# The convolution's two copies move ahead of the last rounding in the first FFN

## The edit

The helper that did activation and rounding is cut in two. In step 7 ScalarE now issues both convolution copies between the two parts; before, they stood behind the rounding of step 7. No instruction is added, taken away or changed in size, and TensorE, VectorE, GpSimd and the DMA queues keep their programs.

```diff
     def activate(self, act, u, f):
+        self.activate_up(act, u, f)
+        self.hidden_hi(act, u, f)
+
+    def activate_up(self, act, u, f):
         act.wait_ge(self.s_up, self.nf * u + f + 1)
         self.nc.scalar.activation(self.up[f % 2][:, :], self.up[f % 2][:, :], self.func,
                                   bias=self.b1[:, f:f + 1]).then_inc(self.s_act, 1)
+
+    def hidden_hi(self, act, u, f):
         act.wait_ge(self.s_act, self.nf * u + f + 1)
         act.wait_ge(self.s_down, self.nf * u + f + 1)
         self.nc.scalar.activation(self.hid[0][:, f % 2, :], self.up[f % 2][:, :], ACT.Copy)\
...
                 for f in range(NF):
-                    ffn.activate(act, b, f)
+                    ffn.activate_up(act, b, f)
+                    if f == 7:
+                        conv_copy(b, 0, first)
+                        conv_copy(b, 1, first)
+                    ffn.hidden_hi(act, b, f)
...
-                conv_copy(b, 0, first)
-                conv_copy(b, 1, first)
                 if not last:
                     ffn.input_hi(act, b + 1, 0)
                     ffn.input_hi(act, b + 1, 1)
```

## The program it belongs to

```python
z = layernorm(z @ W_in + b_in)
cwhz = irfft(rfft(window * h, 2L) * rfft(z, 2L))[:, :L]
dcwhz = cwhz[:, idx]                       # 512 rows of the convolution
xr = x + silu(layernorm(x) @ W1a + b1a) @ W1b + b1b     # first FFN
y  = xr * dcwhz
y  = y + silu(layernorm(y) @ W2a + b2a) @ W2b + b2b     # second FFN
x  = x + y
x  = x + scatter(sigmoid(score) * (gelu(x_sel @ W1 + b1) @ W2 + b2))  # routed FFN
...
```

## Baseline

| | before |
|---|---|
| median of 3 runs | 2586.42 us |
| the profiled execution's own time | 2586.97 us |
| its span in the trace | 2585.2 us |
| TensorE matmul busy | 2452.8 us (95%) |
| VectorE busy | 1485.1 us (57%) |
| ScalarE busy | 951.1 us (37%) |
| granted TensorE clock, mean | 0.984 |
| stretch 698 to 754 us (one batch of the first FFN): TensorE, VectorE, ScalarE busy | 53.87, 48.30, 23.91 us of 56 |
| granted clock there | 1.00 |

### Profiler output for the unedited kernel

How to read it: one execution, slowest core, us unless ns; L and a number is a source line. 1 busy time by engine, 2 the same in 40 slices (tenths; PEclk the granted TensorE clock), 3 DMA queues, 4 the chain that set the end, 5 groups by cost and what they waited for, 6 DMA issues and landing times. The chain is left out here.

```text
span 2585.2 us, 30818 instructions
## 1 busy us (share of the span) xinstructions
PE 2452.8 (95%) x10706; PEld 1957.4 (76%) x10706; DVE 1485.1 (57%) x2671; ACT 951.1 (37%) x1540; POOL 542.0 (21%) x588
## 2 busy tenths in 40 slices
PE   6889999999999999799999999999899999999997
PEld 4467777777777777677787787877678888888886
DVE  7568888888888888366666666665541211211111
ACT  4444444444444443333333333333342222222222
POOL 3211211221211220233344344333010000000000
PEclk9989999999999999899999999999899999999999
DMA  4721111111111111512222222222211110110111
GB/s 175 239 65 41 51 62 48 40 40 40 49 62 48 40 40 39 188 66 98 82 85 94 85 94 84 87 101 87 102 50 17 32 33 0 32 32 4 29 17 17
DMA packets 87745, 167.55 MB, mean 65 GB/s; under 512 B 13796, under 2 KB 14284, under 8 KB 87302
## 3 DMA queue, kind: packets, MB, share of 16 engines
q1 hardware_dynamic: 77958, 141.55, 16.0%
q0 software_dynamic: 9728, 25.24, 4.3%
HBM read 97.18 MB, written 66.28 MB: 63 GB/s over the span
## 5 line engine op out<-in xcount | busy, mean ns | idle before, releaser
L758 DVE TENSOR_TENSOR cf_hidl<-cf_up,cf_hidh 128x512 fp32r<-128x512 f32 x128 | 88.5, 692 | 553.4 <-ACT cf_hidh L747 553.4
L729 PE MATMUL bf_acc<-weights,bf_hidh 128*128 128x512 f32 x1024 | 346.6, 400 | 1.2 <-DVE weights L194 1.2
L729 PE MATMUL af_acc<-weights,af_hidh 128*128 128x512 f32 x1024 | 343.3, 397 | 0.0
L217 PE MATMUL bf_up<-bf_xTh,spectra 128*128 128x512 f32 x1024 | 323.8, 397 | 1.5 <-issue 1.5
L217 PE MATMUL af_up<-af_xTh,weights 128*128 128x512 f32 x1024 | 322.5, 396 | 0.0
L217 PEld LDWEIGHTS bf_up<-bf_xTh,spectra 128*128 128x128 f32 x1024 | 193.5, 189 | 49.4 <-issue 1.8
L1012 DVE TENSOR_TENSOR a_ta<-a_ta,a_tb 128x512 f32<-128x512 f32 x288 | 229.0, 795 | 2.2
L217 PEld LDWEIGHTS af_up<-af_xTh,weights 128*128 128x128 f32 x1024 | 193.0, 188 | 46.6
L729 PEld LDWEIGHTS bf_acc<-weights,bf_hidh 128*128 128x128 f32 x1024 | 192.7, 188 | 45.8 <-DVE weights L194 1.4
L729 PEld LDWEIGHTS af_acc<-weights,af_hidh 128*128 128x128 f32 x1024 | 192.7, 188 | 43.9
L758 DVE TENSOR_TENSOR bf_hidl<-bf_up,bf_hidh 128x512 fp32r<-128x512 f32 x128 | 88.0, 688 | 214.7 <-ACT bf_hidh L747 214.7
(11 more groups left out here) (166 smaller groups left out, 4084.1 us busy)
## 6 DMA issues: line engine op xcount, KB each, us to landing
y_mid<-tokens SPq DMA_DIRECT2D x32, 512.0 KB, 4.0
tokens<-y_mid SPq DMA_DIRECT2D x16, 1024.0 KB, 7.8
b_x<-in_x SPq DMA_DIRECT2D x16, 1024.0 KB, 5.6
out<-rk_u SPq DMA_DIRECT2D x16, 1024.0 KB, 4.3
tokens<-in_x SPq DMA_DIRECT2D x30, 512.0 KB, 7.1
tokens<-rows_by_rank SPq DMA_DIRECT2D x16, 512.0 KB, 4.3
weights_raw<-in_W SPq DMA_DIRECT2D x4, 1024.0 KB, 13.5
weights_raw<-in_W SPq DMA_DIRECT2D x8, 512.0 KB, 9.5
```

The source lines that it names most:

```text
L217: last = pe.matmul(out, a, b, start=(n == 0), stop=(n == len(pairs) - 1))
L729: last = pe.matmul(self.acc[t][:, :], a, b, start=(f == 0 and n == 0), stop=(f == self.nf - 1 and n == 2), skip_group_check=True)
L758: self.nc.vector.tensor_tensor(self.hid[1][:, f % 2, :], self.up[f % 2][:, :], self.hid[0][:, f % 2, :].bitcast(F32), ALU.subtract)\
```

## Expected

TensorE was taken to set the pace in the first FFN; removing its batch-end wait saves 29.4 us (1.96 us in 15 batches; lower figure 26.8), with nearly nothing given back: 2557.5 us, range 2554 to 2562.

## Measured

Change in run time: -1.1%.

The changed kernel takes 2556.83 us (median of 4 runs, 2555.1 to 2559.22), the kernel before 2586.43 us (4 runs, 2584.87 to 2589.31): 29.6 us less, ratio 0.9885 with a 95% interval of 0.9868 to 0.9902. The forecast was 2557.5 us, 2554 to 2562.

A forecast was written before the change was run, and what follows sets the result against it.

The forecast's parts named there:

- The one wait that returns: First FFN, batch end: the next batch's first transposes wait for both convolution copies, 26.8 us, 15 times up to 1.8 us.
- The copies fit into ScalarE's idle stretch: Ahead of step 7's rounding, ScalarE idle 3.92 us: second copy ends near 744.2, some 2 us before the down product.
- The size: Batch ends of the first FFN: 1.96 us a batch saved, 29.4 us in 15 batches; 26.8 us as lower figure.
- Nearly nothing is given back: Behind the batch end: rounding still at 746.47, splits keep their distance from the transposes, VectorE's work shifts along; nearly no loss.
- The other side: Late copies, 1.08 us, hold up rounding and last down product in 16 batches: 17 us added, 2604 us; slower 0.02.

## Afterwards

### Why the prediction was right

**The cause.** TensorE paced the first FFN, and its one long recurring wait was at each batch end, where the next batch's transposes may not overwrite the convolution's two PSUM tiles before ScalarE has copied both out. The copies were late because of the queue's order, not of their data: they stood in ScalarE's queue behind a rounding (its copy of the last activated tile into `hidh`) that waited for the down product just ahead of the transposes. Moved ahead of that rounding they are done 1.76 us before the down product's last matmul starts, the wait (26.8 us in 15 batches) is gone from the trace, and a batch is 53.46 us long instead of 55.48. Measured: 2586.43 us before, 2556.83 us after, 29.6 us less. That the wait itself was worth the time, and not ScalarE's shorter queue behind the rounding, is shown by the changed kernel with one wait more, for that rounding, on the transposes: ScalarE and VectorE keep their programs, and 17.0 us come back (2572.16 us, 12.6 us under the kernel before, which took 2584.76 us in those runs). The 12.6 us left are what the copies themselves had cost behind the rounding. With one of the two copies moved the kernel took 2577.02 us, 7.7 us less than before: the gain follows the end of the last copy.

**"The one wait that returns."** Nearly right. One more wait of TensorE returns 15 times in the first FFN, for the spectrum's copy (`a_zs`), but at most 0.3 us long; the change left it alone (4.5 us in all before, 4.6 after), so nothing in the sum hung on it.

**"The copies fit into ScalarE's idle stretch."** Right. The wait ahead of the rounding went from 3.92 to 2.26 us. With two activations more placed there the kernel still took 2555.11 us; the same two behind the rounding made 2626.06 us.

**The size.** The prediction gave 26.8 us (the wait as the trace counts it) as the lower figure and 29.4 us from the starts: the transposes would follow the last matmul by 0.23 us, the spacing of all matmuls there, instead of 2.19 us, so 1.96 us a batch. The trace of the changed kernel shows 0.23 us, and with it the upper figure. The measured time alone could not have told the two apart: its interval of 0.9868 to 0.9902 stands for 25 to 34 us. A further 0.06 us a batch was not foreseen: without the pause the eight transposes are 1.04 instead of 1.09 us long, and a batch lost 2.02 us in all. The wait's own count is low because it begins at the modelled end of the last matmul, 0.39 us after its start, while the next one starts 0.23 us after that start. The Trainium skill, in Perfetto Trace Analysis, section Tensor Engine Instruction (MATMUL, LD_WEIGHTS), says that the profiler works out a TensorE end time from the instruction's size and does not observe it; by that, gaps are better counted from start to start. This case's traces agree: where 1.80 us were counted as idle, the transposes moved up by 1.96 us.

**"Nearly nothing is given back."** Right. VectorE's waits in the first FFN for ScalarE's high part of the next input, of which it makes the low part, fell from 82.6 to 52.6 us, so it took the shorter batch out of slack. The line before and after the change:

```profile
DVE af_xTl L772 <- ACT af_xTh L753: 82.6, 30, 3.8
DVE af_xTl L778 <- ACT af_xTh L759: 52.6, 30, 1.9
```

The second FFN's first transposes start 29.9 us earlier, so all of it reaches the next stage.

**The other side.** The feared case, copies so late that they hold up the rounding and the last down product (17 us more, 2604 us), did not come about: the rounding starts 0.49 us behind the start of the down product's last matmul in both kernels.

### What to carry over

An instruction whose inputs are ready may stand in its engine's queue behind one that waits for another engine, as the copies here did: the last matmul of their data started at 743.18, the copies at 746.96. Look for the engine's idle time just ahead of a copy that others wait for, and see whether the copy's data were there before it. Work that fits into such an idle stretch was free here (two activations more cost nothing there, and 41.3 us behind the rounding). Count what a TensorE wait is worth from the start of the last matmul to the start of the next, less their usual spacing, not from the idle time alone.

### What was not expected of the hardware

A longer wait of TensorE cost more here than its length. After a pause of 1.80 us in each batch the granted clock stayed at 1.00 and the eight transposes took 1.09 us. With the copies lengthened behind the rounding the pause was 3.06 us, the granted clock was 0.53 in the 3 us behind it (most of the stretch at 1.2 GHz, the lower of the two levels) and 1.00 after that, and the transposes took 1.96 us; the batch lost 1.31 us to the slower matmuls on top of 1.26 us of waiting, and the kernel was 41.3 us slower where the wait alone would have made about 19. The Trainium skill, in TensorE: Matmul & The Clock Gate, Part 1, describes these two levels, 1.2 GHz after idleness and 2.4 GHz after sustained work; the stretches here agree with it. No batch end in these runs had a pause between 1.80 and 2.98 us (2.98 to 3.06 us were the pauses with the lengthened copies), so where the clock begins to fall here stays open.
